# Attention with split q and k: another order of the products, each half written once, and the halves sent to DRAM by GpSimd

## The edit

The staging tiles become one tile of two halves. One transfer writes both to DRAM, each half once (before, the upper one was written twice), and GpSimd issues it, at slots 1, 8, 11, 14, 17, 26, 29 and 31, in front of what it else does in the slot. SyncE reads each head's stacks with four transfers instead of two: the upper half of q broadcast to both places, both halves of k, the lower half of q, and the upper half of k again. In the order of the products q of group 2 comes before v of token tile 3, the banks are rotated, and q of group 2 leaves PSUM in slot 7 (before 9), k of group 2 in slot 10 (before 11).

```diff
--- before.py
+++ after.py
@@ -83,7 +83,8 @@
         ctxT = halves("ctxT", [P, DT, T])
         xnT = halves("xnT", [P, DT, T])
 
-        stage = halves("stage", [P, T])
+        both = sb("stage", [P, 2, T], F32R)
+        stage = both[:, 0], both[:, 1]
 
         q_stack, k_stack = sb("q_stack", [KS, G, T], F32R), sb("k_stack", [KS, G, T], F32R)
         v = sb("v", [P, TT, D])
@@ -140,7 +141,7 @@
             sem(n) for n in ("bn_done", "mv_done", "vare_done", "rstd_done", "nmean_done", "shift_done", "ln_done"))
 
 
-        stacks = nc.dram_tensor("a_stacks", (2, 2, BLK, P, T), F32, kind="Internal").ap()
+        stacks = nc.dram_tensor("a_stacks", (2, 2, 2, P, T), F32, kind="Internal").ap()
 
         block = st.enter_context(nc.Block())
 
@@ -180,38 +181,38 @@
 
         WORK = {
             0: [("v", 0, C, 4, ALL)], 1: [("v", 1, A, 0, 7)], 2: [("v", 1, A, 7, ALL), ("v", 2, B, 0, 2)],
-            3: [("v", 2, B, 2, 6)], 4: [("v", 2, B, 6, 10)], 5: [("v", 2, B, 10, ALL), ("v", 3, A, 0, 7)],
-            6: [("v", 3, A, 7, ALL), ("sums", 3, B)], 7: [("q", 2, C, 0, 9)], 8: [("q", 2, C, 9, ALL), ("k", 2, A, 0, 6)],
-            9: [("k", 2, A, 6, ALL)], 10: [("q", 3, B, 0, 6)], 11: [("q", 3, B, 6, 9)],
-            12: [("q", 3, B, 9, ALL), ("k", 3, A, 0, 2)], 13: [("wo", 0, C, 0, 9)],
-            14: [("wo", 0, C, 9, ALL), ("k", 3, A, 2, 4), ("sums", 0, B)], 15: [("k", 3, A, 4, ALL)],
-            16: [("xt", 1, B), ("wo", 1, C, 0, 6)], 17: [("wo", 1, C, 6, 10), ("xt", 2, A)],
-            18: [("wo", 1, C, 10, ALL), ("xt", 3, B)], 19: [("wo", 2, A, 0, 5), ("ct", 1, B)],
-            20: [("wo", 2, A, 5, 7), ("ct", 2, C)], 21: [("wo", 2, A, 7, 9), ("xt", 0, B)],
-            22: [("ct", 3, C), ("wo", 2, A, 9, ALL), ("q", 0, B, 0, 2)], 23: [("q", 0, B, 2, 8)],
-            24: [("sums", 1, A), ("ct", 0, C), ("q", 0, B, 8, ALL)], 25: [("wo", 3, A, 0, 9)],
-            26: [("wo", 3, A, 9, ALL), ("k", 0, B, 0, 7)], 27: [("k", 0, B, 7, ALL)], 28: [("q", 1, A, 0, 5)],
-            29: [("q", 1, A, 5, ALL), ("k", 1, B, 0, 2)], 30: [("k", 1, B, 2, 7)],
-            31: [("k", 1, B, 7, ALL), ("sums", 2, A), ("v", 0, C, 0, 4)],
+            3: [("v", 2, B, 2, 6)], 4: [("v", 2, B, 6, 10)], 5: [("v", 2, B, 10, ALL), ("q", 2, C, 0, 7)],
+            6: [("q", 2, C, 7, ALL), ("sums", 3, A)], 7: [("v", 3, B, 0, 9)], 8: [("v", 3, B, 9, ALL), ("k", 2, A, 0, 6)],
+            9: [("k", 2, A, 6, ALL)], 10: [("q", 3, C, 0, 6)], 11: [("q", 3, C, 6, 9)],
+            12: [("q", 3, C, 9, ALL), ("k", 3, B, 0, 2)], 13: [("wo", 0, A, 0, 9)],
+            14: [("wo", 0, A, 9, ALL), ("k", 3, B, 2, 4), ("sums", 0, C)], 15: [("k", 3, B, 4, ALL)],
+            16: [("xt", 1, C), ("wo", 1, A, 0, 6)], 17: [("wo", 1, A, 6, 10), ("xt", 2, B)],
+            18: [("wo", 1, A, 10, ALL), ("xt", 3, C)], 19: [("wo", 2, B, 0, 5), ("ct", 1, C)],
+            20: [("wo", 2, B, 5, 7), ("ct", 2, A)], 21: [("wo", 2, B, 7, 9), ("xt", 0, C)],
+            22: [("ct", 3, A), ("wo", 2, B, 9, ALL), ("q", 0, C, 0, 2)], 23: [("q", 0, C, 2, 8)],
+            24: [("sums", 1, B), ("ct", 0, A), ("q", 0, C, 8, ALL)], 25: [("wo", 3, B, 0, 9)],
+            26: [("wo", 3, B, 9, ALL), ("k", 0, C, 0, 7)], 27: [("k", 0, C, 7, ALL)], 28: [("q", 1, B, 0, 5)],
+            29: [("q", 1, B, 5, ALL), ("k", 1, A, 0, 2)], 30: [("k", 1, A, 2, 7)],
+            31: [("k", 1, A, 7, ALL), ("sums", 2, B), ("v", 0, C, 0, 4)],
         }
 
         ON_ACT = {
-            0: [("k", 1, B)], 3: [("halve", 2)], 4: [("v", 0, C), ("v", 1, A)],
-            6: [("v", 2, B)], 7: [("v", 3, A)], 9: [("q", 2, C), ("halve", 3)], 11: [("k", 2, A)],
-            13: [("q", 3, B)], 14: [("norm", 1)], 15: [("norm", 2)], 16: [("k", 3, A), ("norm", 3)], 17: [("xt", 1, B)],
-            18: [("xt", 2, A)], 19: [("xt", 3, B)], 20: [("ct", 1, B)], 21: [("ct", 2, C), ("norm", 0)], 22: [("xt", 0, B)],
-            23: [("ct", 3, C)], 25: [("ct", 0, C), ("q", 0, B)], 28: [("k", 0, B), ("halve", 0)], 29: [("halve", 1)],
-            30: [("q", 1, A)], 31: [("mask", 0)],
+            0: [("k", 1, A)], 3: [("halve", 2)], 4: [("v", 0, C), ("v", 1, A)],
+            6: [("v", 2, B)], 7: [("q", 2, C)], 9: [("v", 3, B), ("halve", 3)], 10: [("k", 2, A)],
+            13: [("q", 3, C)], 14: [("norm", 1)], 15: [("norm", 2)], 16: [("k", 3, B), ("norm", 3)], 17: [("xt", 1, C)],
+            18: [("xt", 2, B)], 19: [("xt", 3, C)], 20: [("ct", 1, C)], 21: [("ct", 2, A), ("norm", 0)], 22: [("xt", 0, C)],
+            23: [("ct", 3, A)], 25: [("ct", 0, A), ("q", 0, C)], 28: [("k", 0, C), ("halve", 0)], 29: [("halve", 1)],
+            30: [("q", 1, B)], 31: [("mask", 0)],
         }
         ON_ACT_LATE = {0: [("mask", 1)], 1: [("keep", 0)], 2: [("keep", 1)]}
 
         ON_DVE = {
-            0: [("scale", 2), ("k", 1, B)], 7: [("invert", 3, B)], 8: [("scale", 3), ("stats", 1)], 9: [("q", 2, C)],
-            10: [("stats", 2)], 11: [("k", 2, A)], 12: [("stats", 3)], 13: [("q", 3, B)], 15: [("invert", 0, B), ("wo", 0, C)],
-            16: [("k", 3, A)], 17: [("scale", 0), ("xt", 1, B)], 18: [("xt", 2, A)],
-            19: [("xt", 3, B), ("wo", 1, C), ("stats", 0)], 20: [("ct", 1, B)], 21: [("ct", 2, C)], 22: [("xt", 0, B)],
-            23: [("ct", 3, C), ("wo", 2, A)], 24: [("invert", 1, A)], 25: [("ct", 0, C), ("q", 0, B), ("scale", 1)],
-            27: [("wo", 3, A)], 28: [("k", 0, B)], 30: [("q", 1, A)], 31: [("invert", 2, A)],
+            0: [("scale", 2), ("k", 1, A)], 7: [("invert", 3, A), ("q", 2, C)], 8: [("scale", 3), ("stats", 1)],
+            10: [("k", 2, A), ("stats", 2)], 12: [("stats", 3)], 13: [("q", 3, C)], 15: [("invert", 0, C), ("wo", 0, A)],
+            16: [("k", 3, B)], 17: [("scale", 0), ("xt", 1, C)], 18: [("xt", 2, B)],
+            19: [("xt", 3, C), ("wo", 1, A), ("stats", 0)], 20: [("ct", 1, C)], 21: [("ct", 2, A)], 22: [("xt", 0, C)],
+            23: [("ct", 3, A), ("wo", 2, B)], 24: [("invert", 1, B)], 25: [("ct", 0, A), ("q", 0, C), ("scale", 1)],
+            27: [("wo", 3, B)], 28: [("k", 0, C)], 30: [("q", 1, B)], 31: [("invert", 2, B)],
         }
 
         ON_POOL = {
@@ -227,7 +228,7 @@
             0: (-3, -2), 1: (-1,), 2: (0,), 3: (1,), 4: (2,), 5: (3,),
         }
 
-        STAGED = {4: ("q", 2), 5: ("k", 2), 6: ("q", 3), 7: ("k", 3), 12: ("q", 0), 13: ("k", 0), 14: ("q", 1), 15: ("k", 1)}
+        STAGED = {1: ("k", 1), 8: ("q", 2), 11: ("k", 2), 14: ("q", 3), 17: ("k", 3), 26: ("q", 0), 29: ("k", 0), 31: ("q", 1)}
         SUMS_BANK = {work[1]: work[2] for parts in WORK.values() for work in parts if work[0] == "sums"}
         LAG = 4
         AV_AT = {(8 * g + 11 + pair) % 32: (g, pair) for g in range(NG) for pair in range(2)}
@@ -278,27 +279,18 @@
                 if k == 2:
                     sp.dma_start(mask8[:], mask[0, 0].rearrange("(p t) k -> p t k", t=TT)).then_inc(mask_loaded, 16)
 
-            def take_to_dram(n, kind, g):
-
-                is_k = int(kind == "k")
-                wait_apart(sp, qk_evac, n_qk(n, g, is_k))
-                for j in range(G):
-                    wait_apart(sp, stacked[j], 32 * (n_group(n, g) - 2))
-                to = stacks[g % 2, is_k]
-                twice = to[0:BLK:2] if is_k else to[0:2]
-                sp.dma_start(twice.rearrange("b p t -> p b t"),
-                             stage[0][:].bitcast(F32).unsqueeze(1).to_broadcast([P, 2, T])).then_inc(staged, 16)
-                sp.dma_start(to[1 if is_k else 2], stage[1][:].bitcast(F32)).then_inc(staged, 16)
-
             def stack_head(n, h):
 
                 j, g = h % G, h // G
                 if j == 0:
-                    wait_apart(sp, staged, 32 * n_qk(n, g, 1))
+                    wait_apart(sp, staged, 16 * n_qk(n, g, 1))
                 wait_apart(sp, st_full, n_tile(n, h, TT - 1) - TT * G)
                 head = slice(j * HD, (j + 1) * HD)
-                sp.dma_start(q_stack[:MROW, j].bitcast(F32), stacks[g % 2, 0, :, head]).then_inc(stacked[j], 16)
-                sp.dma_start(k_stack[:MROW, j].bitcast(F32), stacks[g % 2, 1, :, head]).then_inc(stacked[j], 16)
+                q, k = stacks[g % 2, 0, :, head], stacks[g % 2, 1, :, head]
+                sp.dma_start(q_stack[:2 * HD, j].bitcast(F32), q[0:1].to_broadcast([2, HD, T])).then_inc(stacked[j], 16)
+                sp.dma_start(k_stack[:2 * HD, j].bitcast(F32), k).then_inc(stacked[j], 16)
+                sp.dma_start(q_stack[2 * HD:MROW, j].bitcast(F32), q[1]).then_inc(stacked[j], 16)
+                sp.dma_start(k_stack[2 * HD:MROW, j].bitcast(F32), k[0]).then_inc(stacked[j], 16)
 
             def maxima_rows(n, h):
 
@@ -320,16 +312,7 @@
                             stack_head(i, h + 2)
                     elif nxt:
                         stack_head(i + 1, h + 2 - H)
-                    if cur and h % G == G - 1:
-                        maxima_rows(i, h)
-                    if h in STAGED:
-                        kind, g = STAGED[h]
-                        if h > 8:
```

(32 more changed lines are left out.)

## The program it belongs to

```python
def _L0_xattn_ref(queries, keys, values, mask, Wq, bq, Wk, bk, Wv, bv, Wo, bo):
    q = split_heads(queries @ Wq + bq)      # 16 batches, 16 heads of 32, 512 tokens
    k = split_heads(keys @ Wk + bk)
    v = split_heads(values @ Wv + bv)
    scores = jnp.einsum('bhqd,bhkd->bhqk', q, k) / jnp.sqrt(jnp.float32(HD))
    scores = jnp.where(mask, jnp.float32(-1000000000000000.0), scores)
    attn = jax.nn.softmax(scores, axis=-1)
    ctx = jnp.einsum('bhqk,bhkd->bhqd', attn, v)
    return ctx @ Wo + bo
...
x = x + jnp.tanh(g_xattn[0]) * _L0_xattn_ref(_layernorm(x), ctx_1024, ctx_1024, mask, ...)
x = x + jnp.tanh(g_ffn[0]) * _L0_ffn_ref(_layernorm(x), ...)   # the feed-forward phase, not touched
```

## Where the time went without the edit

| | |
|---|---|
| median of 2 runs | 3209.4 us (3205.52 to 3213.29) |
| profiled execution | 3184.68 us, its span 3183.1 us |
| mean granted TensorE clock | 0.937 |
| busy share of the span | PE 88%, DVE 59%, ACT 62%, POOL 45% |
| DMA queues | q1 (hardware) 312.62 MB, 27.2% of 16 engines; q0 (software) 67.92 MB, 6.6% |
| writes of the halves, issue to landing, median | upper 3.2 us, lower 6.3 us |
| 1345 to 1490 us: busy | PE 125.71, DVE 85.64, ACT 96.83, POOL 85.75 of 145 us, clock 0.94 |
| 2400 to 3180 us (feed-forward): busy | PE 779.83 of 780 us, clock 1.00 |

### One profiled run, no edit

How to read it: one execution, slowest core, us unless ns; L and a number is a source line. 1 busy time by engine, 2 the same in 40 slices (tenths; PEclk the granted TensorE clock), 3 DMA queues, 4 the chain that set the end, 5 groups by cost and what they waited for, 6 DMA issues and landing times. The chain is left out here.

```text
span 3183.1 us, 49320 instructions
## 1 busy us (share of the span) xinstructions
PE 2808.7 (88%) x12728; PEld 1970.0 (62%) x12728; DVE 1874.7 (59%) x4122; ACT 1977.1 (62%) x3417; POOL 1438.2 (45%) x1403
## 2 busy tenths in 40 slices
PE   5888888888888888888888888885699999999999
PEld 4555555555555555555555555553588888888887
DVE  3656556565565656565565655652666666765664
ACT  3666666666666666666666666763565655655654
POOL 2466665766656556565665655655201011011010
PEclk7899999999999999999899999987899999999999
DMA  4333333333333334333343333421432332323322
GB/s 155 111 130 133 131 127 122 130 136 131 128 119 126 132 123 143 114 131 135 115 150 115 132 128 122 144 106 45 141 114 84 132 106 96 127 93 130 107 81 78
DMA packets 174456, 382.27 MB, mean 120 GB/s; under 512 B 20352, under 2 KB 22400, under 8 KB 174144
## 3 DMA queue, kind: packets, MB, share of 16 engines
q1 hardware_dynamic: 153296, 312.62, 27.2%
q0 software_dynamic: 20976, 67.92, 6.6%
HBM read 245.21 MB, written 134.22 MB: 119 GB/s over the span
## 5 line engine op out<-in xcount | busy, mean ns | idle before, releaser
L773 DVE CUSTOM_DVE_ANT_0 a_unused<-a_psS,a_maskb 128x512 bf16<-128x512 f32 x1024 | 664.7, 686 | 396.3 <-PE a_psS L483 344.0
L655 ACT ACTIVATE a_pT<-a_psX 128x512 f32<-128x512 f32 x1024 | 556.0, 597 | 367.5 <-PE a_psX L493 359.1
L661 ACT ACTIVATE a_psX<-a_maskT 128x512 f32<-128x512 uint8 x1024 | 576.7, 609 | 0.0
L483 PE MATMUL a_psS<-a_k_stack,a_q_stack 96*128 96x512 f32 x1024 | 405.3, 473 | 141.2 <-DMA a_k_stack<-a_stacks 132.8
L416 POOL TENSOR_TENSOR a_psumP<-a_pT 128x512 f32<-128x512 f32 x256 | 329.0, 1285 | 333.4 <-PE a_lin L531 310.5
L493 PE MATMUL a_psX<-a_q_stack,a_k_stack 98*128 98x512 f32 x1024 | 364.6, 433 | 125.9 <-DMA a_q_stack<-a_nm_rows 67.7
L483 PEld LDWEIGHTS a_psS<-a_k_stack,a_q_stack 96*128 96x128 f32 x1024 | 284.3, 315 | 269.0 <-issue 189.7
L419 POOL TENSOR_TENSOR a_psumP<-a_psumP,a_pT 128x512 f32<-128x512 f32 x256 | 329.1, 1286 | 136.0 <-ACT a_pT L655 125.2
L421 POOL TENSOR_TENSOR a_psumP<-a_psumP,a_pT 128x512 f32<-128x512 f32 x256 | 327.8, 1280 | 20.1
L493 PEld LDWEIGHTS a_psX<-a_q_stack,a_k_stack 98*128 98x128 f32 x1024 | 200.3, 201 | 198.9 <-issue 97.0
L521 PE MATMUL a_psC<-a_pT,a_v 128*32 128x512 f32 x2048 | 287.3, 685 | 1.0 <-issue 0.2
(11 more groups left out here) (166 smaller groups left out, 5476.2 us busy)
## 6 DMA issues: line engine op xcount, KB each, us to landing
a_stacks<-a_stage_hi SPq DMA_DIRECT2D x128, 512.0 KB, 3.2
f_raw<-in_L_ffn_W SPq DMA_DIRECT2D x128, 512.0 KB, 5.8
a_q_stack<-a_stacks SPq DMA_DIRECT2D x256, 192.0 KB
a_k_stack<-a_stacks SPq DMA_DIRECT2D x256, 192.0 KB
a_stacks<-a_stage_lo SPq DMA_DIRECT2D x128, 256.0 KB, 6.3
a_tile<-in_x POOLq DMA_DIRECT2D x80, 256.0 KB, 4.4
a_tile<-in_ctx POOLq DMA_DIRECT2D x64, 256.0 KB, 5.5
f_base<-x SPq DMA_DIRECT2D x16, 1024.0 KB, 5.6
```

The source lines that it names most:

```text
L483: nc.tensor.matmul(psS[:, qt % 2], queries[:, qt], k_stack[:MROW, j], start=True, stop=True).then_inc(s_full, 1)
L655: nc.scalar.activation(pT[:, j, kt], psX[:, kt % 2], ACT.Exp).then_inc(exp_done, 1)
L661: nc.scalar.activation(psX[:, kt % 2], maskT[:, kt], ACT.Copy, scale=MASKED).then_inc(seeded, 1)
L773: nc.vector.tensor_tensor_reduce(unused[:, qt % 2], psS[:, qt % 2], maskb[:, qt], -1.0, 3e38, ALU.add, ALU.min, nmax[:, qt:qt + 1]).then_i ...
```

## Timing with the edit

New time over old: 1.0083, so slower.

| | before | changed |
|---|---|---|
| median of the timed runs | 3209.4 us | 3239.15 us (3235.33 to 3242.97, 2 runs) |
| ratio, 95% interval | | 1.0083 (1.0046 to 1.012), slower by less than 2% |
| profiled execution, span | 3184.68 us, 3183.1 us | 3235.33 us, 3233.8 us |
| mean granted TensorE clock | 0.937 | 0.933 |
| written to HBM | 134.22 MB | 100.66 MB |

The profiled execution of before lies 25 us under its timed median and the changed one does not, so differences of time are taken here from the timed runs, and the traces tell where the time goes.

What follows compares the result with a forecast made beforehand. In attention TensorE was taken to be busy with products apart from short waits, 16 us of each batch. Net 6 + 1 - 4 = 3 us a batch, over 15 batches 45 us, gave 3255 us, range 3175 to 3330.

Steps and rivals of the forecast that it cites:

- The late transfer: Before the lower halves, GpSimd reaches k of group 0 late; head 0 read 7 us late, 6 us counted per batch.
- its 6 us: Counted cost per batch of GpSimd's order, out of 7 us lateness at head 0, ScalarE standing still at the same time.
- adds one behind another: GpSimd's adds from 1365.35 run without a break, so it comes to k of group 0 only at 1380.77.
- the length of a batch before: Attention stage of the kernel before: about 11.7 batches of some 137 us in 1600 us.
- What the change gains: Shorter TensorE waits for maxima, stacks and seeds: 4 to 5 us a batch, less about 1 us for issues.
- the extra issues: SyncE's four instead of two issues per head give about 1 us a batch back.
- The order of products: k of group 2 no longer follows q so closely; 1 us of the seeds' 3.7 us a batch gained.
- The waits that would shrink: TensorE's waits per batch: a good third of maxima's 4.2 us, a quarter of stacks' 7.9, 1 us of seeds' 3.7.
- The rows of maxima: Small transfers behind SyncE's waits should come sooner; TensorE's wait loses a good third of 4.2 us a batch.
- The stacks: TensorE's wait for stacks of q and k should lose a quarter of 7.9 us a batch.
- The other side: TensorE has slack at head 0 and a write from its own queue lands sooner: 4 us a batch gained, 3150 us.

## Looking back

### Why the prediction was right, and which of its steps were wrong

The forecast was 3255 us, in a range of 3175 to 3330 us, slower by 45 us; measured were 3239.15 us, slower by 30 us (ratio 1.0083). The main cause of the outcome is one transfer of eight. GpSimd sends k of group 0 only behind its adds of exponentials, 5.7 us in the mean after that k is ready, and ScalarE and then TensorE stand still for it. With this transfer alone given back to SyncE the kernel took 3144.76 us; with it left on GpSimd but issued two slots earlier 3148.88 us. The changed kernel takes 94 and 90 us more.

1. **The late transfer: the mechanism right, the total right, its parts not.** The forecast was that GpSimd would come to this place about 5.5 us after SyncE had, and that this costs 6 us a batch, at head 0 and at ScalarE's staging tile. With all halves sent by SyncE, and the order, the single writing and the four reads of the changed kernel kept, the time was 3143.80 us: 95 us for the sender and its places, 6.4 us in each of 15 batches. In one batch of the changed kernel ScalarE waited 5.94 us for the staging tile, TensorE 5.48 us behind it, and then 2.50 us for the stacks of head 0. But TensorE waits at head 0 in every kernel: 2.0 us in the mean of twelve batches before, 2.3 us with the transfer on SyncE, 3.2 us in the changed kernel. So ScalarE's staging tile brings most of the added waiting, and the later reading of head 0 about 1 us. The price is also not one of waiting alone. When the transfer moved to SyncE, a batch shrank by 6.7 us: 5.0 us less of standing still, and 1.7 us less for the same products, at a mean granted clock of 0.95 in place of 0.92. The forecast had no term for the clock, so that its 6 us fit is in part luck. Nor is the delay the same each time: 7.5 us in eight of thirteen batches, 2.6 to 4.4 us in the others. And what GpSimd does in front of the place is not only adds: in the kernel before it also stood still for 1.75 us, for a load, within the stretch that was read as adds one behind another. A slip without weight is the length of a batch before, put at 137 us; it was 133.8 us.

2. **What the change gains: the sum nearly right, the reason given for part of it wrong.** The prediction put 4 to 5 us a batch on the gain side and 1 us for the extra issues against it, a net of 3 to 4. The order of products and the single writing together, with SyncE as the sender, gave 66 us (3210.23 to 3143.80 us), 4.4 us a batch. But part of the gain was to come from SyncE no longer waiting for the halves in front of the rows of maxima. In sum that bought nothing: with GpSimd sending seven of eight the time was the same as with SyncE sending all (3144.76 and 3143.80 us).

3. **The waits that would shrink: one right, one of the wrong sign.** The rows of maxima were to lose a third of 49.7 us (in 1600 us) and lost nearly all (0.6 us). The stacks were to lose a quarter of 92.8 us and rose to 152.7 us, and still stood at 137.6 us with the late transfer mended. A likely reading is that what TensorE no longer waits for in one place it waits for in the next: without the wait for maxima it arrives sooner at stacks that have not become faster. That the four reads make the stacks later is a rival that was not run apart. Either way a wait's total in a chain like this is no account that can be paid out by quarters.

4. **The order of products: undersized.** It was worth 1 us of the seeds' wait in the forecast. Run alone, with all else as before, it gave 35 us, 2.4 us a batch, of which the trace shows 1.4 us at the seeds.

5. **The other side.** The strongest way to a faster kernel was that TensorE has slack at head 0 and that a write from a queue of its own lands sooner, with 3150 us. Each held in a small part. TensorE had no slack at head 0 itself (it waited there 2.0 us a batch already), but some in front of it: with the transfer at 0.8, 2.5 and 5.7 us behind its data the ratio to the kernel before was 0.9818, 0.9886 and 1.0083, so the first 1.7 us cost less per us than the next 3.2. And k of group 0 landed 3.1 us after its issue by GpSimd (mean of thirteen batches) and 4.1 us by SyncE; over all eight transfers the medians were equal, 6.5 and 6.4 us. Neither makes up for 5.7 us. 3150 us is close to what the kernel takes once that transfer leaves in time.

The Trainium skill, "Perfetto Trace Analysis", section "DMA Optimizations", says that balancing transfers across the engines that can issue them may help if generating descriptors is the bottleneck, that is, if the issuing engine looks busy with slices. SyncE's rows show that it was not: two stack reads (0.75 and 0.71 us) and two rows of maxima (1.14 us) per head and 0.83 us for each of eight writings are about 48 us in a batch of 134 us. The runs agree with the condition, as moving seven of the eight transfers bought nothing.

What stays open: why writing each half once, with four reads, gives 31 us. TensorE's waits for maxima and seeds fall (48.8 to 24.2 and 26.7 to 16.7 us in 1600 us), but those for stacks and context rise by more (89.9 to 112.2 and 7.5 to 27.1 us). Single writing was not run without the new order, nor without the four reads. Open as well is what makes up the whole price of the late transfer: the five of thirteen batches in which it left only 2.6 to 4.4 us late took 135.5 us in the mean, still 5 us more than with the transfer on SyncE.

### What to carry to other kernels

An engine that issues a transfer issues it at its place in its own program, so before a transfer moves to another engine, read in that engine's timeline when it would reach the place, and compare with when the data is ready and when the next reader wants it; a busy share (GpSimd's was 45%) does not tell this. Put the transfer ahead of the work that has slack: here one number in a table, slot 27 instead of 29, was worth 90 us. And look at each transfer by itself, since seven of the eight could move at no cost, although one of the seven, q of group 0, left 3 us behind its data: late is what the next reader waits for, not what leaves late. When TensorE stands still for several us, look at the granted clock behind the wait as well: here it added 1.7 us to 5.0 us of waiting.

### What the runs showed of the hardware that was not expected

- The sender made no difference to the median landing: 6.5 us (GpSimd, software queue) and 6.4 us (SyncE, hardware queue) for the same 512 KB in one transfer of two halves. The single transfers differ, and both ways: k of group 1 landed after 7.7 us by GpSimd and 3.3 us by SyncE, q of group 0 after 5.3 and 7.5 us (means of thirteen batches). The issue itself took 0.74 us on GpSimd and 0.38 us on SyncE. The Trainium skill, "DMA: Bandwidth & Descriptors", section "Specifications", gives about 1 us to the first byte on GpSimd's path and about 0.6 us on SyncE's; beside landings that differ by up to 4 us with their place, no run here shows a difference of that size.
- A read of one head's stacks with four transfers (0.55, 0.52, 0.43 and 0.42 us of issue, medians) held SyncE for 1.92 us against 1.46 us with two (0.75 and 0.71 us). Among these reads the issue costs less for fewer rows (96, 64 and 32), so splitting added 0.46 us per head and not twice the time. It is not the rows alone, as SyncE issues the write of both halves, 256 rows, in 0.38 us. Some issues of the third read took much longer (up to 3.1 us, as in the row below from the changed kernel), for a reason that the traces do not show; with them the mean of the four is 2.28 us.

```profile
1275.53 2.73 SPq L292 DMA_DIRECT2D a_q_stack<-a_stacks  x1
```
